# First attention of an eight-stage transformer kernel: scores made in both orientations instead of turned weights

**Profiler page.** The page is one execution under the profiler, slowest core; times in us unless marked ns, Lnnn a source line. Parts: engine busy times, 40 slices in busy tenths (PEclk is TensorE's granted clock), DMA queues, the critical chain, the costliest instruction groups (busy, mean ns, idle before and its releaser), DMA issues. The chain is left out here.

```text
span 1982.5 us, 29923 instructions
## 1 busy us (share of the span) xinstructions
PE 1670.2 (84%) x10912; PEld 1007.5 (51%) x10912; DVE 1185.9 (60%) x2606; ACT 977.1 (49%) x1547; POOL 471.6 (24%) x546
## 2 busy tenths in 40 slices
PE   5899999989999999931289999869998999998676
PEld 2455555568865565511145555546775344433443
DVE  3576767442335665649857666446444677775376
ACT  1677879732323555533025445536663366566322
POOL 5120210022323223011132321015664323210100
PEclk9899999999998999975589999978999899999698
DMA  6342240010043355010155325031112354140322
GB/s 205 78 96 49 65 94 4 1 64 0 0 126 105 97 149 149 2 49 0 40 149 149 95 74 132 1 121 48 49 49 83 90 149 136 46 117 1 115 85 86
DMA packets 67045, 156.16 MB, mean 79 GB/s; under 512 B 9869, under 2 KB 15382, under 8 KB 66010
## 3 DMA queue, kind: packets, MB, share of 16 engines
q1 hardware_dynamic: 66906, 154.32, 27.8%
HBM read 104.86 MB, written 51.52 MB: 79 GB/s over the span
## 5 line engine op out<-in xcount | busy, mean ns | idle before, releaser
L995 DVE TENSOR_REDUCE a_mx<-PS 128x1 f32<-128x512 f32 (+3 forms) x768 | 394.5, 552 | 195.1 <-PE PS L1237 118.5
L1178 ACT ACTIVATE a_pT<-PS 128x1024 f32<-128x1024 f32 (+3 forms) x384 | 308.7, 811 | 221.9 <-PE PS L1261 152.9
L1232 PE MATMUL PS<-a_k,a_q 64*128 64x512 f32 (+3 forms) x768 | 231.1, 420 | 34.3 <-DVE a_mx L995 24.5
L367 DVE CUSTOM_DVE_ANT_0 PS<-PS,a_dist 128x448 f32<-128x448 f32 x256 | 155.1, 648 | 73.7 <-PE PS L598 72.8
L1252 PE MATMUL PS<-a_q,a_k 64*128 64x512 f32 (+3 forms) x768 | 176.8, 440 | 12.0 <-DVE a_q L1000 6.2
L1275 PE MATMUL PS<-a_pT,a_va 128*32 128x512 f32 (+3 forms) x1536 | 168.6, 511 | 6.0 <-ACT a_raw L1136 6.0
L1232 PEld LDWEIGHTS PS<-a_k,a_q 64*128 64x128 f32 x768 | 107.4, 190 | 107.4 <-DVE a_mx L995 88.2
L498 ACT ACTIVATE a_p<-PS,a_negm 128x448 f32<-128x448 f32 (+1 forms) x256 | 149.2, 639 | 2.5 <-DVE a_negm L367 0.7
L608 PE MATMUL PS<-cst,a_p 128*128 128x128 f32 x1024 | 145.1, 285 | 4.7 <-DVE a_pT L376 2.0
L122 PE MATMUL PS<-cst 128*128 128x512 f32 x202 | 104.4, 647 | 43.9 <-PEq L66 36.7
L1252 PEld LDWEIGHTS PS<-a_q,a_k 64*128 64x128 f32 x768 | 78.5, 188 | 113.9 <-issue 88.3
(11 more groups left out here) (344 smaller groups left out, 3461.3 us busy)
## 6 DMA issues: line engine op xcount, KB each, us to landing
spread_scratch<-a_high SPq DMA_DIRECT2D x96, 256.0 KB, 7.1
a_q<-spread_scratch SPq DMA_DIRECT2D x96, 256.0 KB, 5.7
a_k<-spread_scratch SPq DMA_DIRECT2D x96, 256.0 KB, 6.6
f_gb<-gate_rows SPq DMA_DIRECT2D x68, 256.0 KB, 5.4
spread_scratch<-a_low SPq DMA_DIRECT2D x48, 256.0 KB, 7.5
window_scratch<-a_high SPq DMA_DIRECT2D x24, 256.0 KB, 2.3
a_q<-window_scratch SPq DMA_DIRECT2D x32, 192.0 KB, 5.8
a_k<-window_scratch SPq DMA_DIRECT2D x32, 192.0 KB, 6.3
```

Of the source, the lines that this page charges most:

```text
L367: dve.tensor_tensor_reduce(PS[:, bank, 0:KW], PS[:, bank, 0:KW], dt_[:, off:off + KW], float(slopes[2 * pair + a]), 3e38, ALU.add, ALU.min ...
L995: dve.tensor_reduce(mx[:, gg % 2, qt, 2 * half + a:2 * half + a + 1], PS[:, 4 + a, 0:kw], AX.X, ALU.max).then_inc(max_done, 1)
L1178: act.activation(pT[:, N // 2 % 2, N % 2, :, q0:S], PS[:, 2 * (N % 2):2 * (N % 2) + 2, q0:S], ACT.Exp, scale=SCALE).then_inc(exp_done, 1)
L1232: mm = pe.matmul(ps[:, 0:kw], q[rows, b % 2, pair, qt * P:(qt + 1) * P], k[rows, b % 2, pair, 0:kw], start=True, stop=not causal)
```

**Timings so far.**

| | before |
|---|---|
| median of 3 runs | 1981.44 us |
| profiled execution, its own time / its span | 1984.31 us / 1982.5 us |
| busy over the span: TensorE, VectorE, ScalarE, GpSimd | 84%, 60%, 49%, 24% |
| first attention, last transpose of weights starts at | 389.3 us |
| VectorE distance and minimum, 128x448 (line 367) | 256 of 648 ns |
| ScalarE exponentials, 128x448 (line 498) | 256 of 639 ns |
| ScalarE copies of turned weights (line 506) | 205 of 603 ns |
| DMA rate from 0 to 50 us | 206 GB/s |

**Reference program.**

```
x: (4, 512, 256), normalised; q: 16 heads, k and v: 8 heads (two query heads share one); rope on q and k
dist[i, j] = |i - j|; near = |i - j| <= 32 or i < 64 or j < 64, every other pair is masked
out = softmax(scores of q and k with a slope per head times distance, masked) @ v @ Wo + bo
x = x + out
```

**Change tried.** Each tile of scores is made twice. By queries (`scores`, 24 tiles ahead) it goes to VectorE, which adds the distance and takes the minimum; the minima of four heads are split into a coarse and a fine part on GpSimd, turned on TensorE (`turn_minima`) and copied into rows 32 to 47 and 96 to 111 of `q` by ScalarE and VectorE. By keys (`scores_T`) the product holds the minima and the signed distance as further rows of the contraction (64 rows instead of 48), and one or two half-array products per head (`eye` by `near`, bfloat16, up to 160 columns) correct what lies near the diagonal and outside the window; ScalarE takes the exponential with the slope as its scale straight into the turned layout `pT`. The transposes of the weights and their copies go. The second weight set of the rope goes too: VectorE exchanges the rows with a shuffle, so a batch has 3 projections instead of 6. New constants are loaded at the start: six fills of 256 KB for the scratch memory, two presets of 256 KB and the masks. In all four attentions the pieces of `LAST` behind the last group use banks of their own.

```diff
+    TILES_ = 2 * STEPS
+    LEAD = 24
...
-        negm = sb("negm", [P, 4])
-        p = sb("p", [P, 2 * GH, TB, S])
-        pT = sb("pT", [P, 2, GH, S])
+        mx = sb("mx", [P, 2, TB, GH])
+        mxh = sb("mxh", [P, 2, TB, GH], R32)
+        m = sb("m", [P, 2, TB, P])
+        pT = sb("pT", [P, 3, GH, S])
...
+        eye = sb("eye", [P, 2, P], BF16)
+        near = sb("near", [P, 2, MW], BF16)
...
-        plan = {0: ("turn", 1, 0), 1: ("turn", 1, 1), 2: ("project", 1, 0), 3: ("project", 1, 1), 4: ("group", -1, 2),
-                11: ("values", 1, 0), 12: ("group", -1, 3), 13: ("turn", 1, 2), 14: ("turn", 1, 3), 15: ("project", 1, 2),
-                16: ("heads", -1, 1), 17: ("project", 1, 3), 18: ("outputs", -1, 0), 19: ("outputs", -1, 1),
-                20: ("group", 0, 0), 21: ("project", 1, 4), 22: ("project", 1, 5), 28: ("group", 0, 1),
-                30: ("heads", 0, 0)}
-        LAST = [("heads", NB - 1, 1), ("outputs", NB - 1, 0), ("outputs", NB - 1, 1)]
-        END = FULL + 13
+        plan = {1: ("turn", 1, 0), 2: ("turn", 1, 1), 3: ("group", -1, 3), 4: ("project", 1, 0), 5: ("values", 1, 0),
+                6: ("minima", 0, 1), 8: ("turn", 1, 2), 9: ("turn", 1, 3), 10: ("project", 1, 1), 11: ("group", 0, 0),
+                13: ("project", 1, 2), 14: ("minima", 0, 2), 16: ("heads", -1, 1), 17: ("outputs", -1, 0),
+                18: ("outputs", -1, 1), 19: ("group", 0, 1), 21: ("heads", 0, 0), 22: ("minima", 0, 3),
+                27: ("group", 0, 2), 30: ("minima", 1, 0)}
+        swaps = {5: 0, 11: 1, 14: 2}
+        raised = {7: 0, 12: 1, 15: 2}
+        LAST = [("group", NB - 1, 3), ("heads", NB - 1, 1), ("outputs", NB - 1, 0), ("outputs", NB - 1, 1)]
+
+        def bank_of(kind, b, i):
+
+            if (kind, b, i) not in LAST or kind == "group":
+                return 7
+            return 0 if kind == "heads" else 1 + i
...
+        def tile_of(t):
+
+            j = t % (2 * TB * 2)
+            return t // (4 * TB), TB - 1 - j // 4, j // 2 % 2, j % 2
+
+        def buffer_of(kt):
+
+            return (0, 1, 0, 2)[kt]
+
+        def keys_of(kt):
+            return GLOB if kt == TB - 1 else P
...
+                sp.wait_ge(filled, 16 * 2 * NU)
...
-                def minima(N):
-
-                    b, n = N // STEPS, N % STEPS
-                    pair, qt = n // TB, n % TB
+                def minima(t):
+
+                    gg, qt, half, a = tile_of(t)
                     off = (TB - 1 - qt) * P
-                    for a in range(2):
-                        bank = 2 * (N % 2) + a
-                        dve.wait_ge(s_done, 2 * N + a + 1)
-                        dve.tensor_tensor_reduce(PS[:, bank, 0:KW], PS[:, bank, 0:KW], dt_[:, off:off + KW],
-                                                 float(slopes[2 * pair + a]), 3e38, ALU.add, ALU.min,
-                                                 negm[:, bank:bank + 1]).then_inc(negm_done, 1)
-
-                def keep_turned(e):
-                    J, i = e // GH, e % GH
-                    dve.wait_ge(pt_done, e + 1)
-                    if J >= 2:
-                        dve.wait_ge(pv_done, J - 1)
-                    dve.tensor_copy(pT[:, J % 2, i, :], PS[:, 4 + e % 2, :]).then_inc(turned_dve, 1)
-
-                def rotate(b, i, bank):
-
-                    u, part = i // 2, i % 2
-                    dve.wait_ge(proj_done, 2 * NU * b + i + 1)
-                    if part == 0 and NU * b + u >= 2:
+                    if gg >= 2 and t % (4 * TB) == 0:
+                        dve.wait_ge(m_done, 2 * (gg - 1))
+                    dve.wait_ge(s_done, t + 1)
+                    dve.tensor_tensor_reduce(PS[:, 4 + a, 0:KW], PS[:, 4 + a, 0:KW], dt_[:, off:off + KW], 1.0, 3e38,
+                                             ALU.add, ALU.min,
+                                             mx[:, gg % 2, qt, 2 * half + a:2 * half + a + 1]).then_inc(min_done, 1)
+
+                def keep_minima(b, g):
+                    dve.wait_ge(mT_done, NG * b + g + 1)
+                    dve.tensor_scalar(q[96:112, b % 2, 2 * g:2 * g + 2, :],
+                                      PS[96:112, 7, :].unsqueeze(1).broadcast_to([16, 2, S]), 0.0, None,
+                                      ALU.add).then_inc(mb_done, 1)
...
+                def exchange(b, u):
+
+                    dve.wait_ge(sin_done, NU * b + u + 1)
+                    dve.wait_ge(cos_done, NU * b + u + 1)
+                    dve.stream_shuffle(comp[:, u % 2, 1, :], comp[:, u % 2, 1, :], swap).then_inc(swapped, 1)
...
                 def exponentials(N):
 
                     n = N % STEPS
-                    gg, half, qt = N // 8, n % 8 // TB, n % TB
-                    p0 = GLOB if qt == 0 else 0
+                    kt, half, pair = n % 8 // 2, n % 2, 2 * (n // 8) + n % 2
+                    act.wait_ge(st_done, N + 1)
+                    if N >= 4:
+                        act.wait_ge(pv_done, N // 2 - 1)
+                    rows = slice(0, keys_of(kt))
                     for a in range(2):
-                        bank, i = 2 * (N % 2) + a, 2 * half + a
-                        act.wait_ge(negm_done, 2 * N + a + 1)
-                        if gg >= 2 and qt == 0:
-                            act.wait_ge(pt_done, 4 * GH * (gg - 2) + 3 * GH + i + 1)
-                        act.activation(p[p0:P, GH * (gg % 2) + i, qt, 0:KW], PS[p0:P, bank, 0:KW], ACT.Exp,
-                                       bias=negm[p0:P, bank:bank + 1], scale=-1.0).then_inc(exp_done, 1)
-
-                def keep_turned(e):
-                    J, i = e // GH, e % GH
-                    act.wait_ge(pt_done, e + 1)
-                    if J >= 2:
-                        act.wait_ge(pv_done, J - 1)
-                    act.activation(pT[:, J % 2, i, :], PS[:, 4 + e % 2, :], ACT.Copy).then_inc(turned_act, 1)
...
+                def scores(t):
+
+                    gg, qt, half, a = tile_of(t)
+                    b, g = gg // NG, gg % NG
+                    pair, rows = 2 * g + half, slice(64 * a, 64 * a + 64)
+                    if t % (4 * TB) == 0:
+                        pe.wait_ge(spread[g], 64 * (b + 1))
+                    if t >= 2:
+                        pe.wait_ge(min_done, t - 1)
+                    pe.matmul(PS[:, 4 + a, 0:KW], q[rows, b % 2, pair, qt * P:(qt + 1) * P], k[rows, b % 2, pair, GLOB:S],
+                              start=True, stop=True).then_inc(s_done, 1)
+
+                def scores_T(N):
+
                     b, n = N // STEPS, N % STEPS
-                    g, half, qt = n // 8, n % 8 // TB, n % TB
-                    slot = (NG * b + g) % RING
+                    g, kt, half = n // 8, n % 8 // 2, n % 2
+                    pair, key, width = 2 * g + half, GLOB + kt * P, keys_of(kt)
                     if n % 8 == 0:
-                        pe.wait_ge(spread[g], 64 * (b + 1))
+                        pe.wait_ge(ma_done, NG * b + g + 1)
+                        pe.wait_ge(mb_done, NG * b + g + 1)
                     if N >= 2:
                         pe.wait_ge(exp_done, 2 * (N - 1))
                     for a in range(2):
-                        rows = slice(64 * a, 64 * a + 48)
-                        pe.matmul(PS[:, 2 * (N % 2) + a, 0:KW], q[rows, slot, half, qt * P:(qt + 1) * P],
-                                  k[rows, slot, half, GLOB:S], start=True, stop=True).then_inc(s_done, 1)
-
-                def turn_weights(e):
-
-                    gg, kt, i = e // (4 * GH), e % (4 * GH) // GH, e % GH
-                    pe.wait_ge(exp_done, 16 * gg + (8 if i < 2 else 16))
-                    if e >= 2:
-                        pe.wait_ge(*turned_item(e - 2))
-                    for qt in range(TB):
-                        mm = pe.transpose(PS[:, 4 + e % 2, qt * P:(qt + 1) * P],
-                                          p[:, GH * (gg % 2) + i, qt, kt * P:(kt + 1) * P], ident)
-                    mm.then_inc(pt_done, 1)
...
+                        rows = slice(64 * a, 64 * a + 64)
+                        pe.matmul(PS[0:width, 2 * half + a, GLOB:S], k[rows, b % 2, pair, key:key + width],
+                                  q[rows, b % 2, pair, GLOB:S], start=True, stop=False)
+                    for h in range(width // 64):
+                        first = max(key + (h - 1) * EDGE, GLOB)
+                        skip = first - (key + (h - 1) * EDGE)
+                        cols = min(MW - skip, S - first)
+                        for a in range(2):
+                            rows = slice(64 * a, 64 * a + 64)
+                            mm = pe.matmul(PS[0:width, 2 * half + a, first:first + cols], eye[rows, h, 0:width],
+                                           near[rows, h, skip:skip + cols], start=False, stop=(h == width // 64 - 1))
+                    mm.then_inc(st_done, 1)
...
+                def turn_minima(b, g):
+                    pe.wait_ge(m_done, 2 * (NG * b + g + 1))
```

(118 more changed lines are left out.)

275 lines of the change are left out of this document (150 added, 125 removed).

**Estimate beforehand.** TensorE was taken to bound the first attention. Savings of 66 us (loop), about 10 us (trailing steps) and 4 us (banks), against about 20 us (start) and up to 8 us (loads), gave net about 52 us off: 1930 us, range 1900 to 1965.

**After the run.** The kernel now needs 1.7% less time.

The kernel after takes 1943.77 us (median of 4 runs, 1941.83 to 1945.54) against 1978.9 us before (4 runs); the ratio is 0.9831, 95% interval 0.9806 to 0.9855, so it is faster by 28.7 to 38.4 us, or about 35 us by the medians. The profiled execution has a span of 1940.3 us.

The account below looks back on a forecast made before the run.

Parts of the forecast that it names:

- the saving of the loop: First attention's loop: 128 steps go from 2.62 to 2.10 us each, saving 66 us.
- the longer start: Start of the first attention: 24 tiles must be reduced before the first exponential, costing about 20 us.
- the further loads: Ahead of the first stores: some 2 MB more loads at 206 GB/s, costing up to 8 us.
- the end of the stage: End of the first attention: the 13 trailing steps of the old loop go, saving about 10 us.
- the later attentions: Covered only by the term for bank pieces in four attentions, 4 us saved in all.
- the transposes' 1.15 us a step: First attention: transposes of the weights, 123.0 us of the 280 us stretch, all on the path and removed.
- The old step: First attention before: 214 score products are 107 steps in 280 us, so a step takes 2.62 us.
- The step that failed: New first attention: modelled on the late attention's 2.15 us a step, it takes 2.05 to 2.15 us.
- just below: New first attention: VectorE, with two minima and new copies and shuffles, takes 1.8 to 2.0 us, below the step.
- the milder miss: First attention: VectorE, with two banks for its tiles, sets 2.3 us a step: 1956 us; no chance of its own.
- The small products: First attention, near the diagonal: each bfloat16 half-array pair moves the next start by 0.08 us, 0.14 us a step.
- The way to slower: Small products cost their recorded 0.22 us each, a step 2.73 us, kernel near 2010 us; slower by over 0.5%: 0.05.

**Why the prediction was partly right.**

Forecast were 1930 us in a range of 1900 to 1965 us, with 0.89 for faster; measured are 1943.8 us, 35 us below before where 52 were forecast. The direction was right, and so was the mechanism of the gain: TensorE is relieved of the transposes. The price of the new step was wrong, and with it most of the sum. The total came out as near as it did because smaller terms missed the other way: the saving of the loop was forecast 30 us too high and the longer start 6 us too low, while the further loads cost 6 us less, the end of the stage gave 7.5 us more and the later attentions 6 us more than forecast (-52 + 30 + 6 - 6 - 7.5 - 6 = -35.5 us). That they offset each other was luck.

Below, a step is the work on two heads and 128 queries or keys; a score tile is the product for one head and 128 queries that VectorE reduces, and a by-key product is its second making, for the exponentials. A group's time between starts is the sum of the distances from each of its starts to TensorE's next start, or to its own end where nothing followed sooner.

**Main cause of the gain.** The first attention makes its scores a second time in the turned layout and so no longer turns its weights. That took 1024 transposes off TensorE, 132 us between their starts, and 205 copies of 0.6 us off ScalarE, and brought back a second score product (256, 41 us between starts) and small corrections near the diagonal (448, 26 us). Where TensorE's idle time is put to the instruction that ended it, a step lost 1.07 us of transposes and 0.09 us of projections and gained 0.34 us of by-key products, 0.20 us of corrections and 0.09 us for turning the minima, and its two score tiles went from 0.46 to 0.68 us (means over the loop, in which some steps have none): 2.56 us a step became 2.28 us. With the shorter end and the longer start, the stage and the loads before it became 25.8 us shorter. With the old first attention put back and the change's other edits kept, the kernel took 1966.8 us, and with all of the change 1943.8 us: 23 us are the rewritten stage's, and about 10 us (6.3 to 14.0) come from the edits to the three later attentions.

**Transposes on the path.** The prediction had all of the transposes' 1.15 us a step on the path. That did not hold in the old kernel. With half of them left out of it, 66 us between starts, its first attention was 17.7 us shorter; ScalarE was then busy for 85% of the loop, and the waits of TensorE's weight loads for its exponentials had doubled, from 27.0 to 53.5 us in 240. The sum did not use the 1.15 us, as it took the new step from the last attention, which already made its scores twice.

**The old step.** It was read as 280 / 107 = 2.62 us, but the stretch of 280 us reached to 380 us and the last score product of the old loop started at 372.2 us. Over the loop (46.5 to 372.2 us) it is 2.56 us, so 7 of the 66 us were never in the loop; they lie in the steps behind it, which the sum counted once more.

**The step that failed: 2.10 us a step, with VectorE "just below".** The new step is 2.28 us, so the loop saved 325.7 - 289.4 = 36 us, not 66. VectorE's busy time was estimated at 1.8 to 2.0 us a step, and is 180 us for 103 steps, 1.75 us. It was wrong to conclude that an engine busy for less than the step does not set it. Two banks hold score tiles; VectorE needs 0.64 us for each, with an instruction of 0.14 us behind it that reads the result, its other operations stand in the same queue, and in 240 us of the loop TensorE's weight loads for score tiles stood idle for 37.7 us until a minimum freed a bank. With the minima taken over half the columns, and TensorE's work unchanged, a step took 2.03 us and the stage was 34.7 us shorter, of which at most 9 us could be the higher granted clock (0.98 against 0.95 over the loop). This is the milder miss that the prediction named, VectorE with two banks at 2.3 us a step; its 1956 us were too high because the end and the later attentions gave more.

What went wrong in the sum can be placed. It started from the last attention's step, 2.15 us on 512 columns, and took an eighth off both of its score products. But that step held the same wait: there TensorE's weight loads for score tiles waited 35.7 of 200 us for VectorE's maxima, and VectorE was busy 0.64 us with each tile of 512 columns. (That VectorE paced this step too is read from the waits; no run changed it there.) The new tiles have 448 columns, but VectorE adds distances, takes the minimum and reads it back, and is busy 0.63 us with each. So an eighth fewer columns took nothing off VectorE's work. Between the two stretches (200 us of the last attention before, 240 us of the first after) the score tiles went up from 0.67 to 0.76 us a step with TensorE's waits for them, where 0.07 us less was expected. The by-key product did become shorter, from 0.40 to 0.31 us a step, and the small pieces went from 0.58 to 0.53 us, half of what was expected. The near-diagonal products take 0.20 us between starts instead of 0.14 us. That makes 2.33 us in the stretch and 2.28 us over the loop.

The Trainium skill describes this case in Perfetto Trace Analysis, Optimizing Scalar/DVE Operations: "If Scalar/Vector aren't saturated, but are causing bubbles on other engines, breaking up instructions may allow work to be completed sooner." The trace agrees with its condition (VectorE busy for 180 of 240 us, and TensorE's weight loads idle for it 37.7 us); whether smaller instructions help here no run shows.

**The small products.** The effect of the near-diagonal products on TensorE's next start was forecast at 0.14 us a step, 18 us in all. The kernel without them had a first attention 12.3 us shorter, and 14.5 us shorter when the minima were halved as well. The way to slower, that each costs its recorded 0.24 us, did not come.

**The start.** The 24 score tiles that are reduced ahead of the first exponential cost 26.0 us (48.7 to 74.7 us) for 20 forecast, at a mean granted clock of 0.79. The further loads moved the first score product by 2.2 us (46.5 to 48.7 us) where up to 8 were allowed; 2 MB at the stated 206 GB/s would be 10 us, so most of these loads did not hold it up.

**The end.** From the last product of scores to the end of the last output product the old stage took 29.4 us (372.2 to 401.6 us) and the new one 11.9 us (364.1 to 376.0 us). These 17.5 us stand against about 10 forecast for the trailing steps; they hold this stage's part of the banks of their own too. Sum of the stage: -36 - 17.5 + 26 + 2 = -25.5 us, where -66 - 10 + 20 + 8 = -48 were forecast.

**The later attentions.** Forecast were 4 us for banks of their own in all four; the filling products that were added there had no term. The three later ones alone gave about 10 us. In the traces 4.2 us of it stand behind the last by-key products, with the later attentions' edits alone and at about the same clock (0.85 and 0.86, against 0.80 to 0.86 before), so the term for the banks was sized about right. In the last attention the two blocks of output products behind the loop follow each other at once (1.99 us for both, where each had waited for the other's bank and they took 4.6 us). The granted clock in the second 30 us of these stages rose with the filling products from 0.83, 0.80 and 0.83 to 1.00, 0.99 and 1.00, but their first by-key products came only 0.6 us sooner, summed over the three. The other 6 us stay open: no run had one of the two edits alone.

**What to carry to other kernels.**

Where one engine fills a few buffers and another, in program order, frees them, a busy share of 75% on the second does not mean that it is out of the way: look for its name behind the first one's idle time, and size the step by the whole loop of fill, reduce and release. A step measured elsewhere brings its waits along: before columns are taken off it, see which engine paced it. End the stretch in which steps are counted where the loop ends. Work taken off the busiest engine gives back its time only as far as the next engine has room: 66 us less of transposes brought 17.7 us. Price a small instruction by leaving it out: the distance between two starts overstated it twofold here, and its recorded duration by far more.

**What the runs showed of the hardware.**

- A 448-column exponential of ScalarE from PSUM took 645 ns on 128 partitions with its bias read from memory and 546 ns without; on 64 partitions it took 624 and 531 ns. The Trainium skill has this in ScalarE: Activation LUTs, What ACT_TABLE_LOAD costs: about 93 ns for each pointer operand. The trace agrees, with 99 and 93 ns.
- VectorE's custom addition with minimum took 641 ns on 448 columns and 410 ns on 224, so 1.03 ns a column and some 180 ns besides; reading the result is an instruction of its own, 139 ns for either.
- Four bfloat16 products on half arrays, 160 columns each, moved TensorE's next start by 0.11 us, though each is recorded with 0.24 us.
- In the kernel after, filling products ahead of a loop kept the granted clock at 0.99 to 1.00 for 30 us in which it had been 0.80 to 0.83, in each of three stages; the loop's first product came between 0.8 us later and 1.1 us sooner.
- The last attention's code of before took 330.2 us in one profile and 324.6 us in another, and nearly all of the difference lies in its loop (267.1 against 261.7 us); in the former the granted clock was 0.83 for 30 us around the loop's start, in the latter 0.89. A difference of 5 us between two single profiles of a stage says nothing by itself.
